# Four chained attention layers on one core: the first layer's second feed-forward product written in rows, its residual on GpSimd, a transposition left out, and new orders and PSUM banks

## The chip, the core and the metric

The kernel runs on one NeuronCore of one Trainium2 chip. The metric is device time in microseconds (us) from launch to end. The engines are named as the profile names them: PE is TensorE (PEld its weight loads), DVE is VectorE, ACT is ScalarE, POOL is GpSimd, and SP issues the DMAs.

## The reference

128 sequences of 64 tokens with 128 features pass through four layers one after the other; each layer also reads a context of the same shape. Layers 0 and 1 have 16 heads of 8 features and a feed-forward part of 512; layer 2 is a gate; layer 3 has 16 heads of 64 features.

```python
# layer 0 (causal, strictly below the diagonal; first row's attention is zero)
x = layer_norm(x + attention(x, ctx) @ Wo + bo, ln1_g, ln1_b)
x = layer_norm(x + (relu(x @ W1 + b1) @ W2 + b2), ln2_g, ln2_b)
# layer 1 (no norms)
x = x + attention(x, ctx) @ Wo + bo
x = x + gelu(x @ W1 + b1) @ W2 + b2
# layer 2: after its three iterations only the last routing counts
gate = sigmoid(text_proj @ Wg_t + (routing * vision) @ Wg_v + bg)
x = layer_norm(x + gate * routing * vision, gamma, beta)
# layer 3
x = x + attention(rms_norm(x) @ wq, ctx @ wk, ctx @ wv) @ wo
```

## The kernel before

The 128 sequences are cut into 16 groups of 8, so a group has 512 tokens. Every group takes the same steps, and a step is one kind of work with its indices: `S.1.0` is the scores of layer 1, first four sequences (a quad). Each of the engines PE, ACT, DVE and POOL has its own list of steps, in which the steps of neighbouring groups are interleaved: while group g is in layers 0 and 1, group g-1 is in layers 2 and 3, and the products of the context for layer 3 fill in. The lists are the tables `PLANS` (one for the first group, the second, the middle ones, the last but one and the last); the number behind a step only gives its place. Each engine works through its list strictly in order, and a step waits on semaphores for its inputs and for its PSUM bank. There are 8 banks; `BANKS` says for each group and tile which one, and a tile waits until the tile that held its bank before has been read out.

The steps that matter here, with their engine:

- attention of layers 0 and 1: `S` (PE, scores into four banks), `max` (DVE), `shift` (PE, subtracts the maxima), `exp` (ACT), `sum` (DVE, with a reciprocal), `norm` (POOL, divides), `PT` (PE, four transpositions), `probT` (ACT, out of PSUM), `O` (PE), `ctx` (DVE), `o` (PE, output product). Layer 3 has the same with a 3 behind the name, and `out3` as its output product.
- layer 0 behind the attention: `attout.0` (DVE, residual, into `z[0]`, tokens in the partitions), `stats.0` (DVE), `rstd.0` (POOL), `z.0` (DVE, normalizes `z[0]`), `lnF.0` (PE, four transpositions to features in the partitions), `ln_out.0` (ACT, scale and bias, into `x1T[0]`), `h.0.0` to `h.0.3` (PE), `relu` (ACT, into `hT[0]`, which lies in the tile `room`), `f.0.0` to `f.0.3` (PE, the second feed-forward product, `W2_0` stationary, result with features in the partitions), `ffn.0` (DVE, adds bias and residual), `lnT.1` (PE, four transpositions back to tokens), `stats.1`, `rstd.1`, `z.1` (the latter reading the transposed rows in PSUM), `lnF.1`, `ln_out.1`.
- layer 2: `ffn.1`, `agree` (DVE), `ag` (PE), `amax`, `route`, `gate_pre`, `gp` (PE), `gate`, `vis_route`, `fuse` (DVE), `lnT.2`, `stats.2`, `z.2`, `lnF.2`, `yn`, `yn_low` (DVE), and then `q3.0` to `q3.7`.
- the context's products `k3.0` to `k3.7` and `v3.0` to `v3.7` need only the context. Each is three passes of 512 columns; they may stand anywhere ahead of `S3` and are what PE does while others work.

All of PE's products go through one helper (line 775), all of its transpositions through another (line 784), so rows of the profile are told apart by the names of tiles. In these rows a 32-bit product is two instructions, a transposition one. `cst` holds the identity, `wt` the weights.

Of the kernel before, what the change touches and what calls it, by code (L numbers as in the profile page):

```python
# [36 lines left out]
for _n, _w in [("W1_0", 512), ("W2_0", 512), ("W1_1", 512), ("W2_1", 512), ("wo3", 1024)]:  # L37
# [22 lines left out]
            k3.0@47.7038 v3.5@47.8346 lnF.0@49.2666 h.0.0@49.6616 h.0.2@50.6300 h.0.1@51.3697 f.0.0@51.6349  # L60
            h.0.3@53.7060 f.0.1@55.7402 f.0.2@56.8570 f.0.3@56.9451 v3.2@57.3867 lnT.1@58.5411 lnF.1@63.4254
            q.1@65.2031 S.1.0@65.5433 shift.1.0.3@66.1208 shift.1.0.0@66.6723 k3.5@67.5333 shift.1.0.1@68.9726
            shift.1.0.2@70.9232 v3.6@72.7421 k3.1@77.7189 PT.1.0.3@77.9647 PT.1.0.0@78.1573 PT.1.0.1@79.5369
            PT.1.0.2@80.0380 S.1.1@81.2070 shift.1.1.1@82.3234 shift.1.1.3@83.2682 shift.1.1.0@83.4502
            shift.1.1.2@86.3345 O.1.0@87.0144 PT.1.1.1@87.1879 PT.1.1.0@87.3286 PT.1.1.3@87.3984 PT.1.1.2@87.8689
            O.1.1@88.3121 o.1@89.6424 h.1.3@90.1382 h.1.0@90.2882 h.1.1@92.1638 h.1.2@92.3455 f.1.0@97.2596
            f.1.1@98.0677 f.1.2@98.5410 f.1.3@101.2150 k3.4@105.3820 ag@110.3410 k3.7@113.5220 gp@114.1320
            v3.4@115.8820 k3.3@116.5880 v3.7@116.6470 v3.1@117.1190 v3.0@119.6770 v3.3@119.8970 lnT.2@123.3730
            lnF.2@125.7290 q3.3@127.5660 q3.6@129.1610 q3.4@130.6100 q3.5@131.0950 q3.1@131.5740 q3.2@133.3160
            q3.7@137.5670 q3.0@137.6160 rows@138.2340 S3.0@138.9690 shift3.0.0@139.6870 S3.1@139.9590  # L70
            shift3.0.1@140.5950 shift3.1.1@143.8110 shift3.1.0@144.1230 PT3.0.0@144.3720 PT3.0.1@146.2250
            S3.2@146.3050 O3.0@148.4840 PT3.1.0@148.8260 shift3.2.1@149.7340 PT3.1.1@152.7200 S3.3@153.3430
            shift3.2.0@153.6090 out3.0@154.6540 shift3.3.0@154.6870 O3.1@158.5370 shift3.3.1@159.2370 PT3.2.0@159.6410
            PT3.2.1@161.6710 O3.2@166.0900 out3.1@167.0310 out3.2@168.7080 PT3.3.0@170.6680 PT3.3.1@173.1100
# [20 lines left out]
            xT@0.0830 c_low@5.7942 vis@7.2429 km.0@7.7559 max.0.0.2@10.4701 max.0.0.1@12.2139 max.0.0.0@17.5183
            max.0.0.3@17.9223 sum.0.0.2@18.2376 sum.0.0.1@18.5873 sum.0.0.0@23.8796 sum.0.0.3@25.2451 vm.1@26.9244
            vm.0@27.7141 max.0.1.2@28.2200 max.0.1.0@28.7110 max.0.1.3@29.6108 max.0.1.1@29.6665 sum.0.1.2@30.7272
            sum.0.1.0@35.0450 sum.0.1.1@36.4969 sum.0.1.3@37.7857 ctx.0.0@38.5368 km.1@38.9244 ctx.0.1@42.6665
            attout.0@45.1699 stats.0@47.7312 z.0@49.1375 ffn.0@50.4525 stats.1@51.3407 z.1@54.6162 gv@61.4227
            max.1.0.3@65.3608 max.1.0.0@67.6190 max.1.0.1@68.5224 max.1.0.2@69.2027 sum.1.0.3@70.0014  # L100
            sum.1.0.0@72.2020 sum.1.0.1@73.3369 sum.1.0.2@75.1011 max.1.1.1@81.2071 max.1.1.3@82.5729
            max.1.1.0@83.7178 sum.1.1.1@83.8741 max.1.1.2@83.9913 sum.1.1.0@84.5737 sum.1.1.3@84.6310
            sum.1.1.2@86.1615 ctx.1.0@88.4768 ctx.1.1@89.0130 attout.1@90.3650 ffn.1@101.5840 agree@103.0840
            amax@105.6070 gate_pre@107.7790 vis_route@114.4510 fuse@115.9130 stats.2@117.7280 z.2@120.1610
            y_gamma@120.1870 y_beta@123.7170 yn@125.7410 yn_low@128.0070 rms_own@133.4290 rms_rows@134.7070
            max3.0.0@137.0440 max3.0.1@140.4200 max3.1.0@142.3560 max3.1.1@142.4520 sum3.0.0@142.7800
            sum3.0.1@144.4930 sum3.1.0@147.4130 sum3.1.1@148.0980 max3.2.1@149.3270 max3.2.0@150.4440
            max3.3.0@155.8160 sum3.2.0@156.3040 max3.3.1@158.5320 sum3.2.1@160.4570 sum3.3.0@168.1020
            sum3.3.1@178.2410 out@184.4920""",
        "POOL": """  # L110
            xb@-12.1049 norm.0.0.2@8.2378 norm.0.0.1@13.3061 norm.0.0.0@14.2602 norm.0.0.3@46.8903 norm.0.1.2@48.4059
            norm.0.1.0@48.5641 norm.0.1.1@50.3335 norm.0.1.3@51.8452 rstd.0@52.7550 rstd.1@57.1924 norm.1.0.3@58.6287
            norm.1.0.0@62.2580 norm.1.0.1@65.9049 norm.1.0.2@66.2225 norm.1.1.1@75.5817 norm.1.1.0@76.9864
            norm.1.1.3@80.1260 norm.1.1.2@90.5376 rstd.2@115.4910 rms@122.6100 norm3.0.0@130.0440 norm3.0.1@131.2600
            norm3.1.0@136.2610 norm3.1.1@140.1310 norm3.2.0@155.7750 norm3.2.1@158.0290 norm3.3.0@168.0720
            norm3.3.1@173.9130""",
    },
    1: {
        "PE": """
# [1449 lines left out]
```

## Time and profile before

| | us |
|---|---|
| runs shown | 1482.91, 1483.3, 1477.45 (median 1482.91) |
| span of the profiled execution | 1479.9 |
| PE busy in it | 1400.7 |
| DVE, ACT, POOL busy | 1069.0, 961.1, 504.4 |
| mean granted PE clock | 0.988 |

The profile gives the span of its execution, from the first to the last instruction, and no time of its own around it; the median of the runs lies 3.0 above that span. A busy time is the union of an engine's instructions. A mean duration of a product contains the latency of its end, which overlaps with the next one, so what a product costs in a stream is read from the distance between starts.

### The profile page before, as it was taken

How to read it: one execution, taken by the hardware profiler on the slowest of the kernel's cores; microseconds unless marked ns; L12 is line 12 of the kernel's file. 1: busy time of each engine (PE TensorE's matmuls, PEld its weight loads, DVE VectorE, ACT ScalarE, POOL GpSimd, SP SyncE). 2: the span in 40 equal slices, each digit the busy share in tenths (PEclk: the TensorE clock that was granted, in tenths of full speed). 3: DMA queues.
4: the chain of work that ended last, by engine and by line, in shares of the span. 5: the costliest groups of instructions: out<-in, count | busy, mean ns of one | idle time of the engine just before them, and what ended most of it. 6: DMA issues, size and time to landing. Idle time of an engine off the chain costs nothing.

```text
span 1479.9 us, 48812 instructions
## 1 busy us (share of the span) xinstructions
PE 1400.7 (95%) x20359; PEld 1034.4 (70%) x20359; DVE 1069.0 (72%) x2647; ACT 961.1 (65%) x1879; POOL 504.4 (34%) x539
## 2 busy tenths in 40 slices
PE   5789999999999999999999999999999999999987
PEld 3456766767677676767768676776867767686756
DVE  6477768677786867778676776867678686777743
ACT  4255767667676766767577676767757676666755
POOL 3131513325243341513324251332524234151402
PEclk9889999999999999999999999999999999999999
DMA  4000000000000000000000000000000000000000
GB/s 146 15 2 2 4 22 3 23 1 17 9 3 24 2 24 2 17 9 3 23 2 24 2 3 22 3 23 2 17 8 3 23 17 9 2 10 1 3 8 10
DMA packets 27798, 20.01 MB, mean 14 GB/s; under 512 B 1088, under 2 KB 27200, under 8 KB 27328
## 3 DMA queue, kind: packets, MB, share of 16 engines
q1 hardware_dynamic: 27584, 16.90, 3.9%
q8 instruction: 166, 2.72, 0.8%
q14 instruction: 48, 0.39, 0.1%
HBM read 12.70 MB, written 4.19 MB: 11 GB/s over the span
## 4 chain that ended last, share of the span: by engine, by line
PE 77%; DVE 12%; ACT 4%; POOL 4%; issue 3%; DMA 0%; SPq 0%; POOLq 0%; DVEq 0%; ACTq 0%
PE bank L775 63%; PE bank L784 13%; ACT prob L1154 2%; DVE sums L1490 1%; POOL rstd L1214 1%; DVE z L1401 1%; ACT probT L1086 1%; POOL prob L1227 1%; DVE stats L1386 1%; DVE half_ctx L1355 1%; DVE negmax L1484 1%; POOL prob L1207 1%; DVE negmax L1336 1%; DVE aT L1362 1%; DVE amax L1414 1%
## 5 line engine op out<-in xcount | busy, mean ns | idle before, releaser
L1207 POOL TENSOR_TENSOR prob<-prob,rinv 128x512 f32<-128x512 f32 x256 | 261.5, 1043 | 327.2 <-DVE rinv L1343 326.6
L784 PE MATMUL bank<-cst,prob 128*128 128x128 f32 x1536 | 208.6, 276 | 12.0 <-POOL prob L1227 6.1
L1227 POOL TENSOR_TENSOR prob<-prob,rinv 128x512 f32<-128x512 f32 x128 | 132.6, 1043 | 222.6 <-DVE rinv L1494 222.1
L784 PEld LDWEIGHTS bank<-cst,prob 128*128 128x128 f32 x1536 | 172.6, 141 | 47.9 <-issue 37.6
L1086 ACT ACTIVATE probT<-bank 128x512 f32<-128x512 f32 x256 | 140.1, 602 | 97.5 <-PE bank L784 94.9
L1079 ACT ACTIVATE prob<-bank 128x512 f32<-128x512 f32 x256 | 141.8, 603 | 73.7 <-PE bank L775 73.4
L1336 DVE TENSOR_REDUCE negmax<-bank 128x8 bf16<-128x512 f32 x256 | 161.3, 682 | 35.7 <-PE bank L775 35.7
L1341 DVE TENSOR_REDUCE sums<-prob 128x8 f32<-128x512 f32 x256 | 167.4, 654 | 19.7 <-ACT prob L1079 19.2
L775 PE MATMUL bank<-negmax,ident_b 128*128 128x512 bf16 x384 | 125.4, 389 | 8.0 <-DVE negmax L1336 4.2
L1154 ACT ACTIVATE prob<-bank,rms_rows 128x256 f32<-128x256 f32 x256 | 105.9, 481 | 37.3 <-PE bank L775 37.3
L775 PEld LDWEIGHTS bank<-wt,Q 128*128 128x128 f32 x1024 | 121.7, 192 | 7.9 <-issue 5.9
L775 PE MATMUL bank<-room,wt 128*128 128x512 f32 x256 | 123.4, 603 | 0.0
L775 PE MATMUL bank<-wt,Q 128*128 128x128 f32 x1024 | 122.9, 276 | 0.0
L1211 POOL TENSOR_TENSOR var_eps<-mv,ln_eps 128x4 f32<-128x4 f32 x48 | 14.6, 305 | 286.3 <-DVE mv L1391 286.3
L1484 DVE TENSOR_REDUCE negmax<-bank 128x8 bf16<-128x512 f32 x128 | 82.7, 660 | 27.3 <-PE bank L775 27.2
L1490 DVE TENSOR_REDUCE sums<-prob 128x8 f32<-128x512 f32 x128 | 85.5, 668 | 19.1 <-ACT prob L1154 18.6
L1167 ACT ACTIVATE Q<-bank 128x512 f32<-128x512 f32 x128 | 75.2, 605 | 37.1 <-PE bank L775 36.9
L1131 ACT ACTIVATE K<-bank 128x512 f32<-128x512 f32 x128 | 74.5, 613 | 35.1 <-PE bank L775 35.0
L1162 ACT ACTIVATE prob3T<-bank 128x512 f32<-128x512 f32 x128 | 76.8, 608 | 27.5 <-PE bank L784 26.7
L1136 ACT ACTIVATE V<-bank 128x512 f32<-128x512 f32 x128 | 71.6, 604 | 30.4 <-PE bank L775 30.2
L775 PE MATMUL bank<-room 32*128 32x128 f32 x2048 | 72.9, 280 | 15.7 <-ACT prob L1079 10.5
L1355 DVE TENSOR_SCALAR half_ctx<-bank,cst,vec 128x126 f32<-128x126 f32 (+1 forms) x128 | 46.2, 403 | 57.3 <-PE bank L775 57.2
(168 smaller groups left out, 2982.4 us busy)
## 6 DMA issues: line engine op xcount, KB each, us to landing
x_in<-in_x SPq DMA_DIRECT2D x16, 256.0 KB, 3.0
c_in<-in_ctx SPq DMA_DIRECT2D x16, 256.0 KB, 3.3
out<-y SPq DMA_DIRECT2D x16, 256.0 KB, 2.3
Q<-in_split_weights SPq DMA_DIRECT2D x1, 1536.0 KB, 9.1
wt<-in_weights SPq DMA_DIRECT2D x1, 1024.0 KB, 10.7
wt<-in_weights SPq DMA_DIRECT2D x1, 640.0 KB, 6.1
wt<-in_weights SPq DMA_DIRECT2D x4, 128.0 KB, 10.3
cst<-in_constants SPq DMA_DIRECT2D x1, 229.0 KB, 2.6
```

Of the source, the lines that this page charges most:

```text
L775: return nc.tensor.matmul(o, lhsT, rhs, start=start, stop=stop, skip_group_check=True)
L784: last = nc.tensor.transpose(o[:, k * P:(k + 1) * P], src(k), ident)
L1079: nc.scalar.activation(prob[l][:, t].rearrange("p c k -> p (c k)"), bank(g, "S", l, u, t)[:, :], ACT.Exp, scale=SCALE8).then_inc(exp_ready ...
L1086: nc.scalar.activation(probT[:, t].rearrange("p s q -> p (s q)"), bank(g, "PT", l, u, t)[:, :], ACT.Identity).then_inc(probT_ready.sem, 1)
L1154: last = nc.scalar.activation(prob3[:, m % 2, :, i, :].rearrange("p (t e) k -> p t e k", e=2)[:, :, e, :], bank(g, "S3", m, e)[:, 256 * i: ...
L1162: nc.scalar.activation(prob3T[:, 4 * h:4 * h + 4, :].rearrange("p j q -> p (j q)"), bank(g, "PT3", m, h)[:, :], ACT.Identity).then_inc(pro ...
L1207: nc.gpsimd.tensor_tensor(pr, pr, ri, ALU.mult).then_inc(norm_ready.sem, 1)
L1227: nc.gpsimd.tensor_tensor(pr, pr, ri, ALU.mult).then_inc(norm3_ready.sem, 1)
L1336: nc.vector.tensor_reduce(negmax[l][:, t, :], bank(g, "S", l, u, t)[:, :].rearrange("p (c k) -> p c k", c=8), AX.X, ALU.max, negate=True). ...
L1341: nc.vector.tensor_reduce(sums[l][:, t, :], prob[l][:, t], AX.X, ALU.add).then_inc(sum_ready.sem, 1)
L1484: nc.vector.tensor_reduce(negmax3[:, m % 2, e, :], bank(g, "S3", m, e)[:, :].rearrange("p (c k) -> p c k", c=8), AX.X, ALU.max, negate=Tru ...
L1490: nc.vector.tensor_reduce(sums3[:, m % 2, 4 * h:4 * h + 4].rearrange("p j i -> p (j i)"), prob3[:, m % 2, 4 * h:4 * h + 4].rearrange("p j ...
```

## The change

`f.0` now has `hT[0]` stationary and `W2_0` moving: 16 products of 128 columns in place of 4 of 512, and the result comes out with tokens in the partitions. So `lnT.1` is gone; `stats.1` and `z.1` read `z[0]` in SBUF. The residual is what `lnF.0` transposes, without scale and bias; a new POOL step `res` multiplies `z[0]` by the scale and adds bias plus `b2_0`, both spread over the rows once at the start (`g1_rows`, `b1_rows`). To make space for these, `w_text`, `w_gate`, `gamma` and `beta` now lie in columns of `wt` whose weights have been used by then; the loads of `gamma` and `beta` wait for that. All orders and all banks are new.

```diff
+        w_text, w_gate, gamma, beta = w("WtT"), w("WgtT"), w("Wv0"), w("Wv1")
...
+            sp.wait_ge(low_v, 1)
             sp.dma_start(gamma[:, :], gamma_rows).then_inc(rest_loaded, 16)
             sp.dma_start(beta[:, :], beta_rows).then_inc(rest_loaded, 16)
...
-                    pe.wait_ge(*(ffn_ready(g, 0) if n == 1 else fused_ready(g)))
-                    src = x1T[0] if n == 1 else x2T
-                    transpose4(bank(g, "lnT", n), lambda k: src[:, k * P:(k + 1) * P]).then_inc(lnT_filled.sem, 1)
+                    pe.wait_ge(*fused_ready(g))
+                    transpose4(bank(g, "lnT", n), lambda k: x2T[:, k * P:(k + 1) * P]).then_inc(lnT_filled.sem, 1)
...
-                    mm(bank(g, "f", l)[:, :], w(f"W2_{l}", j * P), hT[l][:, j, :], start=(j == 0), stop=(j == FT - 1))\
-                        .then_inc(ffn_step.sem, 1)
+                    if l == 0:
+
+                        for k in range(CH):
+                            last = mm(bank(g, "f", 0)[:, k * P:(k + 1) * P], hT[0][:, j, k * P:(k + 1) * P], w("W2_0", j * P),
+                                      start=(j == 0 and k == 0), stop=(j == FT - 1))
+                        last.then_inc(ffn_step.sem, 1)
+                    else:
+                        mm(bank(g, "f", 1)[:, :], w("W2_1", j * P), hT[1][:, j, :], start=(j == 0), stop=(j == FT - 1))\
+                            .then_inc(ffn_step.sem, 1)
...
-                mm(text_bank[:, 3 * P:4 * P], bo_columns, ident, start=False).then_inc(text_filled, 1)
+                for i, columns in enumerate((bo_columns, g1_columns, b1_columns)):
+                    last = mm(rows_bank[:, i * P:(i + 1) * P], columns, ident, start=(i == 0))
+                last.then_inc(text_filled, 1)
...
+                elif kind == "res":
+                    pool.wait_ge(*lnF_filled(g, 0))
+                    nc.gpsimd.tensor_tensor(z[0][:, :, :], z[0][:, :, :], g1_rows[:, :].unsqueeze(1).broadcast_to([P, CH, P]),
+                                            ALU.mult).then_inc(scaled_ready.sem, 1)
+                    pool.wait_ge(*scaled_ready(g))
+                    nc.gpsimd.tensor_tensor(z[0][:, :, :], z[0][:, :, :], b1_rows[:, :].unsqueeze(1).broadcast_to([P, CH, P]),
+                                            ALU.add).then_inc(residual_ready.sem, 1)
...
+                    if l == 0:
+                        dve.wait_ge(*residual_ready(g))
+                        nc.vector.tensor_tensor(z[0][:, :, :], bank(g, "f", 0)[:, :].rearrange("p (c f) -> p c f", c=CH),
+                                                z[0][:, :, :], ALU.add).then_inc(ffn_ready.sem, 1)
```

The rows below are from the built programs; a row is one instruction or a run of like ones, and the line numbers of the two programs differ. First PE in the first group, from `lnF.0` to `S.1.0`; `x1T,wt` is `h.0`, `room,wt` or `wt,room` is `f.0`, `cst,x1T` is `lnT.1`, `xT,wt` and the three passes behind it are the second group's `q.0` and `k.0`, `causal_rows` and the `room` row behind it its `S.0.0`, `x2T,wt` is `q.1`, the last row `S.1.0`. Before:

```order
L784 MATMUL bank<-cst,z 128x128 x4
...
L775 MATMUL bank<-room,wt 128x512 x3
...
L784 MATMUL bank<-cst,x1T 128x128 x4
...
L775 MATMUL bank<-xT,wt 128x512
L784 MATMUL bank<-cst,z 128x128 x4
L775 MATMUL bank<-causal_rows,causal_pick 128x8x32 x8
L775 MATMUL bank<-room 128x2x64 x16
L775 MATMUL bank<-x2T,wt 128x512
L775 MATMUL bank<-room 128x2x64 x16
```

And now:

```order
L764 MATMUL bank<-cst,z 128x128 x4
L755 MATMUL bank<-x1T,wt 128x512 x4
L755 MATMUL bank<-wt,room 128x128 x16
L755 MATMUL bank<-xT,wt 128x512
...
L755 MATMUL bank<-causal_rows,causal_pick 128x8x32 x8
L755 MATMUL bank<-room 128x2x64 x16
L764 MATMUL bank<-cst,z 128x128 x4
L755 MATMUL bank<-x2T,wt 128x512
L755 MATMUL bank<-negmax,ident_b 128x512 x4
L755 MATMUL bank<-room 128x2x64 x16
```

`f.0` is 16 products, `lnT.1` is gone, and `S.0.0` of the second group has moved in front of `lnF.1` (the second `cst,z`).

Next PE in the first group's layer 1, right behind the last row above: `negmax` rows are shifts, the sets of three passes are `k3` and `v3`, `cst,prob` is `PT`, `room 128x2x64` is `S.1.1`. Before:

```order
L775 MATMUL bank<-negmax,ident_b 128x512 x3
...
L775 MATMUL bank<-negmax,ident_b 128x512
L784 MATMUL bank<-cst,prob 128x128 x16
L775 MATMUL bank<-room 128x2x64 x16
```

And now:

```order
L755 MATMUL bank<-negmax,ident_b 128x512 x2
...
L755 MATMUL bank<-negmax,ident_b 128x512 x2
L755 MATMUL bank<-room 128x2x64 x16
...
L764 MATMUL bank<-cst,prob 128x128 x4
```

`S.1.1` stood behind the sixteen transpositions of the first quad and stands ahead of them now; the same has been done with `S.0.1`.

Last PE in the last group's layer 3: `K,Q` is `S3` (32 of them one step, 64 two), `cst,prob` is `PT3`, `prob3T,V` is `O3`, `wt,Q` is `out3`. Before:

```order
L775 MATMUL bank<-K,Q 64x64 x64
L775 MATMUL bank<-negmax,ident_b 128x512 x4
L784 MATMUL bank<-cst,prob 128x128 x8
L775 MATMUL bank<-K,Q 64x64 x32
L775 MATMUL bank<-prob3T,V 64x64 x32
```

And now:

```order
L755 MATMUL bank<-K,Q 64x64 x64
L755 MATMUL bank<-negmax,ident_b 128x512 x3
L755 MATMUL bank<-K,Q 64x64 x32
L755 MATMUL bank<-negmax,ident_b 128x512
L755 MATMUL bank<-K,Q 64x64 x32
L764 MATMUL bank<-cst,prob 128x128 x8
```

All four `S3` of the last group now stand in front of its first transpositions.

## Rows read from the trace of the kernel before

**Rows 1.** The page's first line.

```profile
span 1479.9 us, 48812 instructions
```

**Rows 2.** Busy time by stage; columns: length, each engine's busy time (instructions), granted clock, DMA.

```profile
0.00:100.00 100.00, 68.17 (x671) 45.32 (x672) 59.90 (x163) 38.99 (x67) 30.48 (x37) 0.90 0.20 60
100.00:200.00 100.00, 94.89 (x1383) 66.91 (x1383) 73.31 (x175) 65.51 (x126) 31.90 (x34) 0.98 0.04 10
200.00:1300.00 1100.00, 1075.66 (x15787) 798.01 (x15790) 831.14 (x2057) 747.35 (x1469) 387.63 (x412) 1.00 0.04 11
...
1400.00:1480.00 80.00, 65.01 (x921) 51.26 (x919) 31.66 (x74) 41.49 (x85) 15.44 (x17) 0.93 0.03 8
sum 1480.00, PE 1400.67 PEld 1034.44 DVE 1068.96 ACT 961.07 POOL 504.40; mean PE 280.13 PEld 206.89 DVE 213.79 ACT 192.21 POOL 100.88
```

**Rows 3.** What PE waited for from 200 to 1300: us, times, longest.

```profile
PE bank L775 <- ACT prob L1079: 10.2, 13, 1.1
...
PE bank L784 <- DVE z L1401: 2.5, 10, 0.8
```

**Rows 4.** PE in order of time, middle of the run: start, length, work, count.

```profile
658.10 3.60 PE L775 MATMUL bank<-x1T,wt 128*128 128x512 f32 x8
661.53 0.60 PE L784 MATMUL bank<-cst,z 128*128 128x128 f32 x4
661.97 3.60 PE L775 MATMUL bank<-room,wt 128*128 128x512 f32 x8
...
702.45 3.73 PE L775 MATMUL bank<-wt,Q 128*128 128x128 f32 x32
706.01 3.22 PE L784 MATMUL bank<-cst,prob 128*128 128x128 f32 x28
```

**Rows 5.** From `o.0` to `lnF.0` in the same turn, in order of time.

```profile
649.21 1.05 PE L775 MATMUL bank<-wt,aT 128*128 128x128 f32 x8
650.21 0.68 DVE L1437 TENSOR_TENSOR room<-room,vis_route 128x512 f32<-128x512 f32 x1
650.81 0.68 DVE L1369 TENSOR_TENSOR z<-bank,xb 128x512 f32<-128x512 f32 x1
655.10 1.12 DVE L1401 TENSOR_SCALAR z<-z,mv,rstd 128x128 f32<-128x128 f32 x4 [0.91 <-POOL rstd L1214]
656.36 0.63 PE L784 MATMUL bank<-cst,z 128*128 128x128 f32 x4 [0.16 <-DVE z L1401]
```

**Rows 6.** POOL's addition of the same form as `res`, grouped over the run.

```profile
L1197 POOL TENSOR_TENSOR xb<-x_in,bo_rows 128x512 f32<-128x512 f32 x16 | 20.5, 1284 | 13.0 <-DVE bg_half L1285 13.0
```

**Rows 7.** The first group, in order of time: `S.0.1`, `z.0`, `lnF.0`, `lnF.1`, `S.1.0`, `S.1.1`, `o.1`.

```profile
29.06 0.40 PE L775 MATMUL bank<-causal_rows,causal_pick 32*128 32x256 bf16 x8
...
46.69 2.05 DVE L1401 TENSOR_SCALAR z<-z,mv,rstd 128x128 f32<-128x128 f32 x4 [0.84 <-POOL rstd L1214]
48.89 0.80 PE L784 MATMUL bank<-cst,z 128*128 128x128 f32 x4 [3.89 <-DVE z L1401]
66.32 1.09 PE L784 MATMUL bank<-cst,z 128*128 128x128 f32 x4 [2.77 <-DVE z L1401]
72.55 1.62 PE L775 MATMUL bank<-room 32*128 32x128 f32 x32 [1.79 <-ACT room L1069]
84.28 1.17 PE L775 MATMUL bank<-room 32*128 32x128 f32 x32 [1.05 <-ACT probT L1086]
97.72 1.10 PE L775 MATMUL bank<-aT,wt 128*128 128x512 f32 x2 [0.86 <-DVE aT L1362]
```

**Rows 8.** The last group: `lnT.2`, first `q3`, `rows`, first `PT3`.

```profile
1431.18 0.70 PE L784 MATMUL bank<-cst,x2T 128*128 128x128 f32 x4 [3.54 <-DVE x2T L1444]
...
1439.65 0.47 PE L775 MATMUL bank<-yn_high,w_high 128*128 128x512 f32 x1 [2.38 <-DVE yn_low L1466]
...
1445.24 0.28 PE L775 MATMUL bank<-rms_own,cst 128*128 128x8 f32 x2
...
1452.65 2.09 PE L784 MATMUL bank<-cst,prob 128*128 128x128 f32 x8 [2.19 <-POOL prob L1227]
```

More of the change, by code:

```diff
@@ L60 @@
[L60 to L74, printed above, removed]
@@ L94 @@
-        "DVE": """
[L95 to L109, printed above, removed]
@@ L110 @@
-        "POOL": """
[L111 to L116, printed above, removed]
+            xT@-900.000 cT@-899.000 q.0@-898.000 vis@-123.302 k.0@-83.649 v.0@-51.015 S.0.0@-34.793
@@ new lines @@
+            h.1.2@87.789 h.1.3@87.818 f.1.0@95.642 f.1.1@95.661 f.1.2@95.662 f.1.3@95.663 ag@98.733 v3.7@99.988
+            gp@100.714 k3.3@101.821 k3.4@101.822 v3.4@102.743 v3.1@102.904 k3.7@103.614 v3.3@104.121 lnT.2@107.671
+            lnF.2@112.021 q3.3@114.673 q3.2@115.685 q3.5@115.753 q3.0@115.836 q3.1@116.924 q3.6@118.243 q3.4@118.244
+            q3.7@120.422 S3.0@122.324 rows@125.274 shift3.0.0@125.777 S3.1@126.062 shift3.0.1@126.336
+            shift3.1.1@128.096 shift3.1.0@128.858 S3.2@130.330 PT3.0.0@131.823 PT3.0.1@132.129 S3.3@133.607
@@ new lines @@
+            v3.6@101.739 k3.0@103.212 v3.5@103.440 k3.4@103.799 v3.7@103.800 k3.3@104.105 v3.1@105.140 k3.5@105.141
+            v3.4@105.142 k3.6@105.537 v3.0@105.538 v3.3@105.680 lnT.2@105.792 lnF.2@112.605 q3.4@117.691 q3.1@118.381
+            q3.0@119.114 q3.5@119.790 q3.7@120.566 q3.2@120.760 q3.3@121.287 q3.6@122.245 rows@126.018 S3.1@126.019
+            S3.0@126.781 shift3.0.0@127.069 shift3.0.1@129.795 shift3.1.0@130.380 shift3.1.1@132.639 S3.2@133.534
+            PT3.0.0@136.640 PT3.0.1@137.504 S3.3@138.355 O3.0@139.085 shift3.2.0@139.314 PT3.1.1@140.366
@@ new lines @@
+            v3.3@99.498 k3.0@101.475 k3.6@101.650 v3.5@101.651 k3.5@102.480 v3.1@102.482 k3.3@102.990 v3.2@103.362
+            v3.4@103.467 k3.7@103.666 v3.7@103.667 lnT.2@106.651 k3.4@107.705 lnF.2@113.809 q3.1@114.526 q3.3@115.022
+            q3.0@115.055 q3.2@115.114 q3.7@115.882 q3.4@116.451 q3.6@119.390 q3.5@119.501 S3.0@121.192 rows@123.221
+            shift3.0.1@123.335 S3.1@126.693 shift3.0.0@129.390 shift3.1.0@131.140 shift3.1.1@132.357 S3.3@132.358
+            PT3.0.1@134.688 PT3.0.0@134.753 S3.2@135.146 O3.0@137.252 shift3.2.0@137.266 PT3.1.0@140.116
@@ new lines @@
+            ag@137.023 v3.7@137.832 k3.5@139.771 gp@139.772 v3.0@146.199 k3.4@146.201 v3.3@147.296 v3.1@148.041
+            k3.7@150.094 lnT.2@151.078 v3.6@151.079 v3.2@159.371 k3.3@162.585 v3.4@163.295 k3.0@164.110 lnF.2@165.141
+            v3.5@165.867 q3.7@166.761 q3.3@167.078 q3.0@168.022 q3.6@168.134 q3.2@170.938 q3.1@171.845 q3.4@172.419
+            q3.5@173.484 rows@175.014 S3.0@177.078 S3.1@180.141 shift3.0.1@181.808 shift3.0.0@183.088
+            shift3.1.1@183.321 S3.2@183.492 shift3.1.0@183.792 S3.3@184.601 PT3.0.1@184.655 PT3.0.0@192.045
@@ L373 @@
     },
 }
-TURN = 89.4057
+TURN = 85.718
 TILES = """
@@ L1398, in step @@
                     dve.wait_ge(*rstd_ready(g, n))
-                    rows = bank(g, "lnT", n)[:, :].rearrange("p (c f) -> p c f", c=CH) if n else z[0]
+                    rows = bank(g, "lnT", 2)[:, :].rearrange("p (c f) -> p c f", c=CH) if n == 2 else z[0]
                     for k in range(CH):
```

570 lines of the change are left out of this document (284 added, 286 removed).

## The prediction

> **What bounds the kernel now.** I read the page first, for the span [rows 1], then the busy time by stage. In the sum of the stages PE is busy 1400.67 of 1480 us and no other engine comes near it [rows 2], so PE's list decides, and a change pays only by PE work that it removes or PE idle time that it fills. The stages differ. From 200 to 1300 us PE is busy 1075.66 of 1100 at a granted clock of 1.00: only 24.3 us are left there. The first 100 us hold 31.8 us of idle PE at a clock of .90, the last 80 us 15.0 at .93, and 100 to 200 us another 5.1 [rows 2]. The reader is to see that the first 100 and the last 80 us, an eighth of the span, hold 46.8 of the 79.3 us that PE idles.
>
> Then the waits of PE in the steady part: the largest is for an exponential, 10.2 us in 13 waits, so once per turn (the stretch in which one group's steps stand in the lists) and .78 long; the next is `lnF.0` for `z`, 2.5 us in 10 [rows 3]. The remaining 11.6 of the 24.3 us are smaller waits. Last the timelines of the first and the last group, which show each wait at its place [rows 7, 8].
>
> **Layer 0 in rows, on PE.** The old `f.0` starts at 661.97; the eight instructions of `h.0`, of the same shape, take 3.43 us from start to start (658.10 to 661.53) [rows 4]. The new one is 32 instructions of 128 columns. The nearest rows are those of `out3`, `wt,Q`: 32 of 128 columns in 3.56 us (702.45 to 706.01) [rows 4], so 3.56, +.13. `lnT.1` took what four transpositions take, .44 (661.53 to 661.97) [rows 4]. Net -.31 per group, -5 over 16. The bounds: the new form could be no dearer than the old, -.44 per group or -7. At the other end `o.0`, also 128 columns in eight instructions, shows 1.05 us [rows 5], .131 each with the latency of its end in it; 32 of them make 4.2, which is +.3 per group or +5. I take 3.56, since it is a start-to-start distance of a stream of the same form and count.
>
> Here the Trainium skill speaks against the change: "TensorE: Matmul & The Clock Gate", section "Back-to-back issue gap", gives some 81 ns for a pair of weight load and product at 128 columns and 131 ns at 512, so a column would cost 2.5 times as much in short products. The row does not show that here: .111 for 128 columns against .429 for 512 is the same per column. By the page's ratio, as an estimate, `f.0` would take 8.5 us.
>
> **The residual on POOL.** `res` is two operations, each like the addition `xb` at 1284 ns in the mean [rows 6], so 2.57 us. It may start when `lnF.0` is through, some .6 us after 656.36 [rows 5], and must be done when `f.0` is, at 661.97 + 3.6 = 665.5 [rows 4]; that leaves 5.9 us of slack if POOL is free at once, less what `rstd.2` of the neighbouring group, now ahead of it, holds back. Cover: `lnF.0`, `h.0` and `f.0` on PE. I cost it at 0. Without the cover `ffn.0`, then `stats.1`, `rstd.1`, `z.1` and `lnF.1` would be late, at most 2.6 us per turn. DVE loses nothing: `ffn.0` remains one pass over 512 columns, and `z.1` now reads SBUF as `z.0` does (1.12 [rows 5]).
>
> **Orders and banks in the steady part.** The exponential that `S.1.0` waits for held its bank. In the new tables the bank's last tile, an `S3` scores tile, stands four or five steps back on PE rather than two, so most of the 10.2 us [rows 3] should go. But other places got tighter. Two shifts of layer 3 now stand nearer to their maxima, `ag` has one product in front rather than several, and on DVE the chain `attout.0`, `stats.0`, `z.0`, `lnF.0` has changed neighbours: `vis_route` stood ahead of `attout.0` (650.21, .68 [rows 5]); now `vis_route`, a gating product, the transposed copy of `x` and `fuse` stand between `stats.0` and `z.0`, in the .91 that `z.0` waits for `rstd.0` anyway [rows 5], and the previous group's `out` has gone in front of the gate's first step. Queued behind a late `z.0` are `lnF.0`, `ln_out.0` and all of `h.0`. Against that stand ten products of the context between `o.0` and `lnF.0`, where there were eight and `lnT.2`; one is .70 long (see `q3` below). Bounds: all of the exponential's wait goes and nothing comes, -10; two new waits of .8 per turn in place of the one, +10. I see no reason for either end and take 0.
>
> **The first 200 us.** All from [rows 7]. At the start `text` and the two new row tiles are four more PE passes and three more copies ahead of the first `q.0`: +1.4, as an estimate. `S.0.1` (29.06) now goes ahead of the sixteen transpositions of the first quad, so its maxima and exponentials start sooner by about that many transpositions, 16 x .11 = 1.8, and the copies in between: -3. `z.0` took 2.05 there beside POOL's `xb`, against 1.12 in the steady part [rows 5]; `xb` has moved: -.9. `lnF.1` waited 2.77 for `z.1`; `lnT.1` is gone from that chain (.44), `z.1` reads SBUF, and the second group's `S.0.0` fills what remains: -2. `S.1.1` starts 11.7 after `S.1.0` (84.28 and 72.55), behind sixteen transpositions and a wait of 1.05, and now stands ahead of them; the second quad's chain to `o.1` (97.72, wait .86) thus starts earlier, of which the waits and the transpositions come back: -4. With small things, -8. The bounds: the 3.89 in front of `lnF.0` stays a wait in either program, and if the new idle places eat the gains, 0; if the waits named here (2.77, 1.79, 1.05, .86) all go with the transpositions and the copies on top, -13. The loads of `gamma` and `beta`, now behind a wait on SP, are needed only by `z.2`'s successors and cost nothing unless loads queued behind them on SP are late; that is the second group's input, wanted late in the first group's stretch.
>
> **The last 80 us.** All from [rows 8]. `lnT.2` waits 3.54 for `fuse`; five context products now stand between `gp` and `lnT.2`, 3.5 us at .70 each (eight `q3` from 1439.65 to 1445.24 are 5.59). That is not all gain, since they are missing before `gp`: between `f.1` and the first `q3` stand 14 such products instead of 12, so the chain hides 1.4 us more, and with the wait of 2.38 shortened I take -2. Four `S3` ahead of the first `PT3` fill its wait of 2.19 for `norm3`, and the third and fourth quad's maxima and exponentials start earlier: -4, about the wait and as much again down the chain. Sum -6, with bounds of -1 (only the two extra products) and -9 (3.54 + 2.38 + 2.19, and 1 more).
>
> **Sum.** -5 + 0 - 8 - 6 = -19. The profiled execution spans 1479.9 [rows 1], so 1461 in a span; the median of the runs stands 3.0 above it, so 1464.
>
> **The rivals.**
> - *The steady waits go too.* `S.1.0` no longer waits, and the new neighbours are covered: another -10 from the exponential and half of the other 14 us, -18 in all: 1446. For it: PE's steady list has only to lose waits, not work. Against: DVE and ACT are busy three quarters of that stage [rows 2], so something is always nearly late.
> - *Only waits changed places.* PE's work falls by 5, the ends' gains stay at their lower bounds (0 and -1), the steady part gives +1: 1478, no change. For it: PE's list at the ends is bound by chains through DVE, ACT and POOL, and a step moved forward pushes another back.
> - *Slower: `lnF.0` late in each turn.* The steps named above stand ahead of `z.0` on DVE, .68 and more each [rows 5]; two of them beyond the .91 make `z.0` late. It decides once `lnF.0` waits 19/14 = 1.4 us longer per turn (no gain left) and is measurably slower from 1.9 us. At 3 us, +42 - 19: about 1506. Against: ten products of .70 in front of `lnF.0` give 7 us for `attout.0` to `z.0`, which took 5.4 from 650.81 to its end [rows 5].
> - *Short products don't overlap.* The eight of `o.0` last 1.05, .16 more than eight times .111 [rows 4, 5]; if each of the 32 of `f.0` kept such an end of .16 to itself, it would cost .27, 8.7 in all: +5.3 in place of +.13 in each of 16 groups, +82 - 19, about 1546. Against: the rows of `wt,Q` [rows 4], where 32 such products follow each other at .111.
>
> By the section of the Trainium skill named above, on "TensorE: Matmul & The Clock Gate", this last one would be the case.
>
> **How the numbers follow.** A measurement of this kernel tells about .5% from no change, 7.4 us. The forecast, 1464, has .60, with its own range of 1452 to 1475 (the bounds of the three terms, not all at once). The rival with vanishing waits has .14, the exchange of waits .15, the late `lnF.0` .08, the short products .03. Faster by over .5% (under 1475.5) are the first two, .74; same .15; slower .11. The range from 1446 to 1481 takes in the forecast, the exchange, and half of the first rival: about .82.
>
> **What the profile would show.** Right: `f.0` as 32 instructions of 128 columns with .11 from start to start, no transposition of `x1T`; `lnF.0` of the first group some 3 us earlier than 48.89, `lnF.1` 5 earlier than 66.32, `S.1.1` far ahead of 84.28, `o.1` 5 to 9 earlier than 97.72; PE's idle time from 200 to 1300 still 15 to 35 us, with the exponential's wait ahead of `S.1.0` gone and others in its place; the last group's first `PT3` with little wait. Wrong: `lnF.0` waiting over 1.5 us in the steady turns, `ffn.0` waiting for POOL, a pitch of `f.0` well above .11, or a third of the first 200 us idle as before.

## The result, and the profile after

| | us | runs |
|---|---|---|
| before | 1481.3 median | 1477.5 to 1483.3 |
| after | 1430.9 median | 1430.1 to 1432.4 |

The ratio is 0.966 (95% interval 0.965 to 0.968): 50 us faster, where 19 were forecast and the range ended at 1446. The profiled execution spans 1428.6. Its busy time by stage (columns as in [rows 2]):

```profile
0.00:100.00 100.00, 77.91 (x887) 53.70 (x890) 70.56 (x189) 49.57 (x85) 37.17 (x43) 0.97 0.19 60
100.00:200.00 100.00, 98.92 (x1388) 75.18 (x1372) 79.99 (x211) 65.95 (x129) 38.36 (x41) 1.00 0.04 10
200.00:1250.00 1050.00, 1040.82 (x15695) 802.85 (x15697) 803.89 (x1985) 726.84 (x1433) 412.56 (x425) 1.00 0.04 11
...
1350.00:1428.60 78.60, 66.51 (x1086) 51.51 (x1079) 36.25 (x83) 44.92 (x92) 17.58 (x19) 0.99 0.03 9
sum 1428.60, PE 1381.62 PEld 1058.75 DVE 1066.08 ACT 957.45 POOL 548.97; mean PE 276.32 PEld 211.75 DVE 213.22 ACT 191.49 POOL 109.79
```

Two things are to be seen against [rows 2]. PE idles 47.0 us instead of 79.3. And PE is busy 19.1 us less, although the form of `f.0` and the lost transpositions were forecast at only 5: the granted clock is .97, 1.00 and .99 at the ends, where it was .90, .98 and .93. Where the 51 us of span lie is read from the starts of `o.1`, PE's output product of layer 1, which each group has once. Of before, groups 1, 13 and 15 (group 0 is in [rows 7]):

```profile
184.14 1.10 PE L775 MATMUL bank<-aT,wt 128*128 128x512 f32 x2 [0.39 <-DVE aT L1362]
...
1238.36 1.10 PE L775 MATMUL bank<-aT,wt 128*128 128x512 f32 x2 [0.39 <-DVE aT L1362]
...
1410.19 1.10 PE L775 MATMUL bank<-aT,wt 128*128 128x512 f32 x2 [0.38 <-DVE aT L1362]
```

Of after, groups 0, 1, 13 and 15:

```profile
84.55 1.10 PE L755 MATMUL bank<-aT,wt 128*128 128x512 f32 x2
...
162.76 1.02 PE L755 MATMUL bank<-aT,wt 128*128 128x512 f32 x2
...
1198.61 1.02 PE L755 MATMUL bank<-aT,wt 128*128 128x512 f32 x2
...
1365.11 1.10 PE L755 MATMUL bank<-aT,wt 128*128 128x512 f32 x2 [0.39 <-DVE aT L1363]
```

The distances between them, and to both ends of the span:

| stretch | before | after | change |
|---|---|---|---|
| start to `o.1` of group 0 | 97.72 | 84.55 | -13.2 |
| to `o.1` of group 1 | 86.42 | 78.21 | -8.2 |
| twelve turns, to group 13 | 1054.22 | 1035.85 | -18.4 |
| two turns, to group 15 | 171.83 | 166.50 | -5.3 |
| to the end | 69.71 | 63.49 | -6.2 |

The second line holds some work that has moved into the first (`S.0.1` of group 1 now stands ahead of group 0's `o.1`). The first is from one execution: in e7 and e11 below, which share the first group with after, that `o.1` comes at 86.6, so 11.1 to 13.2 is safer. What PE waited for from 200 to 1250 us, after:

```profile
PE bank L755 <- issue: 6.3, 19, 1.1
PE bank L755 <- ACT prob L1142: 0.9, 1, 0.9
PE bank L764 <- issue: 0.6, 2, 0.4
PE bank L755 <- DVE yn_low L1471: 0.3, 1, 0.3
```

All waits for other engines that came once per turn are gone, those of [rows 3] and these two of before (200 to 1300 us):

```profile
PE bank L784 <- POOL prob L1227: 3.1, 12, 0.3
PE bank L775 <- ACT probT L1086: 2.8, 12, 0.2
```

What is left is "issue", idle time for which the profile shows no cause (2.1 us in 6 before). Now `f.0` and `res` in a middle turn, in order of time on PE, POOL and DVE (`wt,room` is `f.0`, cut in two by an `lnF.2`; the POOL rows are `res`; the DVE row is `ffn.0`):

```profile
630.48 1.05 PE L755 MATMUL bank<-wt,room 128*128 128x128 f32 x8
631.37 0.60 PE L764 MATMUL bank<-cst,z 128*128 128x128 f32 x4
631.81 2.84 PE L755 MATMUL bank<-wt,room 128*128 128x128 f32 x24
634.41 0.48 PE L755 MATMUL bank<-c_high,w_high 128*128 128x512 f32 x1
```

```profile
627.96 1.27 POOL L1206 TENSOR_TENSOR z<-z,g_rows 128x512 f32<-128x512 f32 x1
629.31 1.27 POOL L1209 TENSOR_TENSOR z<-z,b_rows 128x512 f32<-128x512 f32 x1
```

```profile
634.69 0.69 DVE L1380 TENSOR_TENSOR z<-bank,z 128x512 f32<-128x512 f32 x1 [0.48 <-PE bank L755]
```

`f.0` takes .89 and 2.60 from start to start, 3.49 for 32 instructions (3.56 forecast). `res` ends at 630.6, four us before `ffn.0`, which waits for PE alone. The first group after, to be held against [rows 7]:

```profile
26.34 0.40 PE L755 MATMUL bank<-causal_rows,causal_pick 32*128 32x256 bf16 x8
...
45.47 1.08 PE L764 MATMUL bank<-cst,z 128*128 128x128 f32 x4 [2.95 <-DVE z L1406]
47.51 2.90 PE L755 MATMUL bank<-x1T,wt 128*128 128x512 f32 x3 [0.96 <-ACT x1T L1081]
...
60.73 1.17 PE L755 MATMUL bank<-room 32*128 32x128 f32 x32 [1.79 <-DVE room L1319]
61.85 0.65 PE L764 MATMUL bank<-cst,z 128*128 128x128 f32 x4
...
66.36 1.17 PE L755 MATMUL bank<-room 32*128 32x128 f32 x32
...
70.42 1.17 PE L755 MATMUL bank<-room 32*128 32x128 f32 x32
```

`lnF.0` is 3.4 earlier, `lnF.1` 4.5 and without a wait of its own (the 1.79 just before it belongs to `S.0.0` of the second group, which waits for its own input in `room`), `S.1.1` follows `S.1.0` by 4.1 instead of 11.7. The last group, beside [rows 8]: `lnT.2`, the first `q3`, the first `PT3`.

```profile
1384.78 0.63 PE L764 MATMUL bank<-cst,x2T 128*128 128x128 f32 x4 [1.46 <-DVE x2T L1449]
...
1392.81 0.47 PE L755 MATMUL bank<-yn_high,w_high 128*128 128x512 f32 x1 [1.69 <-DVE yn_low L1471]
...
1405.77 0.63 PE L764 MATMUL bank<-cst,prob 128*128 128x128 f32 x4 [0.28 <-POOL prob L1222]
```

### The profile page after: what moved, and what is told of

Same layout as the page of the kernel before. It is cut to its first block, busy times and chain, and to the rows that moved or that the text cites. A ratio compares the mean times of both kernels' runs of the same rounds, so it can differ in the third digit from the quotient of the medians.

```text
span 1428.6 us, 49510 instructions
## 1 busy us (share of the span) xinstructions
PE 1381.6 (97%) x20683; PEld 1058.8 (74%) x20683; DVE 1066.1 (75%) x2651; ACT 957.4 (67%) x1879; POOL 549.0 (38%) x571
## 4 chain that ended last, share of the span: by engine, by line
PE 90%; DVE 5%; issue 2%; ACT 2%; POOL 1%; DMA 0%; SPq 0%; DVEq 0%; ACTq 0%; POOLq 0%
PE bank L755 75%; PE bank L764 15%; DVE negmax L1337 1%; DVE negmax L1489 1%; DVE sums L1495 1%; POOL prob L1195 0%; ACT probT L1074 0%; POOL rstd L1202 0%; DVE z L1406 0%; DVE stats L1391 0%; ACT prob L1142 0%; DMA vec<-in_vectors 0%; ACT prob L1067 0%; DVE sums L1342 0%; DVE half_ctx L1356 0%
## 5 line engine op out<-in xcount | busy, mean ns | idle before, releaser
L1195 POOL TENSOR_TENSOR prob<-prob,rinv 128x512 f32<-128x512 f32 x256 | 266.8, 1063 | 276.2 <-DVE rinv L1344 276.1
L764 PE MATMUL bank<-cst,prob 128*128 128x128 f32 x1536 | 216.8, 276 | 2.3 <-POOL prob L1222 1.1
L1222 POOL TENSOR_TENSOR prob<-prob,rinv 128x512 f32<-128x512 f32 x128 | 131.8, 1042 | 213.9 <-DVE rinv L1499 213.8
L1337 DVE TENSOR_REDUCE negmax<-bank 128x8 bf16<-128x512 f32 x256 | 158.9, 675 | 35.0 <-PE bank L755 34.9
L1067 ACT ACTIVATE prob<-bank 128x512 f32<-128x512 f32 x256 | 147.5, 602 | 43.1 <-PE bank L755 41.7
L755 PE MATMUL bank<-negmax,ident_b 128*128 128x512 bf16 x384 | 132.6, 383 | 3.5 <-DVE negmax L1337 1.9
L755 PE MATMUL bank<-wt,Q 128*128 128x128 f32 x1024 | 125.9, 276 | 0.0
L1155 ACT ACTIVATE Q<-bank 128x512 f32<-128x512 f32 x128 | 70.5, 602 | 44.7 <-PE bank L755 44.7
L1489 DVE TENSOR_REDUCE negmax<-bank 128x8 bf16<-128x512 f32 x128 | 81.5, 669 | 21.9 <-PE bank L755 21.6
L1134 ACT ACTIVATE Q<-bank 128x512 f32<-128x512 f32 x128 | 71.5, 598 | 18.9 <-PE bank L755 16.7
L755 PEld LDWEIGHTS bank<-K,Q 64*64 64x64 f32 x4096 | 66.4, 134 | 22.6 <-issue 17.8
L755 PEld LDWEIGHTS bank<-prob3T,V 64*64 64x64 f32 x4096 | 66.8, 134 | 20.7 <-issue 15.1
L755 PE MATMUL bank<-prob3T,V 64*64 64x64 f32 x4096 | 76.1, 221 | 5.5 <-issue 4.7
## 6 DMA issues: line engine op xcount, KB each, us to landing
wt<-in_weights SPq DMA_DIRECT2D x4, 128.0 KB, 10.4
```

The source lines that it names most:

```text
L755: return nc.tensor.matmul(o, lhsT, rhs, start=start, stop=stop, skip_group_check=True)
L764: last = nc.tensor.transpose(o[:, k * P:(k + 1) * P], src(k), ident)
L1067: nc.scalar.activation(prob[l][:, t].rearrange("p c k -> p (c k)"), bank(g, "S", l, u, t)[:, :], ACT.Exp, scale=SCALE8).then_inc(exp_ready ...
L1195: nc.gpsimd.tensor_tensor(pr, pr, ri, ALU.mult).then_inc(norm_ready.sem, 1)
L1222: nc.gpsimd.tensor_tensor(pr, pr, ri, ALU.mult).then_inc(norm3_ready.sem, 1)
L1337: nc.vector.tensor_reduce(negmax[l][:, t, :], bank(g, "S", l, u, t)[:, :].rearrange("p (c k) -> p c k", c=8), AX.X, ALU.max, negate=True). ...
```

## The experiments

Medians of four runs (ten for e5). The runs of before measured beside them had medians of 1481.6 to 1482.7; those of after were taken apart, so an experiment on the changed kernel is set against their 1430.1 to 1432.4 (median 1430.9).

**e1 and e5: the form without the orders.** The changed code gets `PLANS`, `TURN` and `BANKS` of before, without `lnT.1`. Only the place of `res` had to be chosen. The middle groups' list of POOL, e1 and then e5:

```diff
-            norm.0.1.0@14.7383 norm.0.1.3@17.7426 norm.0.1.1@20.4264 rstd.0@25.8453 res@34.3140 rstd.1@34.3150 norm.1.0.3@63.5011
+            norm.0.1.0@14.7383 norm.0.1.3@17.7426 norm.0.1.1@20.4264 rstd.0@25.8453 res@28.0353 rstd.1@34.3150 norm.1.0.3@63.5011
```

> The changed code (f.0 in rows, res on GpSimd, no lnT.1, shared columns) with the orders and banks of the kernel before; res stands right ahead of rstd.1. Theory A (the form is worth its 5 us of PE work and a shorter chain in the first group; the rest of the 50 us comes from orders and banks): 1472 to 1477 us, and the wait of S.1.0 for the exponential stays at about .8 per turn. Rival B (the form itself pays in every turn, because lnF.1 and what is behind it come earlier): 1445 to 1455, and that wait is gone.

1526.7 us, ratio 1.030 (1.028 to 1.032): neither theory. POOL of e1 in a middle turn, with the neighbour's `rms` ahead of `res`, and DVE's `ffn.0`:

```profile
683.41 0.20 POOL L1239 TENSOR_TENSOR ms_eps<-msum,rms_eps 128x4 f32<-128x4 f32 x1 [7.58 <-ACT z L1137]
683.69 1.01 POOL L1241 TENSOR_TENSOR rms<-ms_eps,half 128x4 f32<-128x4 f32 x1
684.66 1.29 POOL L1232 TENSOR_TENSOR z<-z,g_rows 128x512 f32<-128x512 f32 x1
```

```profile
687.40 0.69 DVE L1406 TENSOR_TENSOR z<-bank,z 128x512 f32<-128x512 f32 x1 [4.25 <-POOL z L1235]
```

POOL stood 7.58 us in front of `rms`, though `res` could have run. `ffn.0` came late, the bank of `f.0` was not free, and PE, whose next product wanted that bank, waited 26.1 us in 13 turns. This is the lack of cover of the prediction, from a step ahead of `res` rather than from `res` itself.

> As e1 (the changed code, orders and banks of before), but res stands on POOL directly behind rstd.2 of the neighbouring group and ahead of its rms, which in e1 held it back until the squares were in. Theory A (the place of res on POOL made the 45 us of e1; the form itself is worth its 5 us and a little of the first group's chain): 1473 to 1479 us, and the 26 us of waits for ffn.0's consumers are gone. Rival B (rows do not fit the old orders at all, since DVE's steps behind ffn.0 wait for POOL in any place): 1490 or more.

1480.2 us, ratio 0.999 (0.998 to 1.001): the form alone can't be told from no change. `o.1` of group 13 is at 1234.83, and from group 1 on each turn is .23 shorter, near the .31 forecast. But the wait for the exponential stands as before (10.4 us in 13), and the last stretch, at a clock of .89 in this execution, gave back 2 of the 3 us. So theory A holds in its mechanism (PE's 26 us of waits for `ffn.0` are gone), but its size was missed: 1480.2 lies outside its 1473 to 1479.

**e2: another bank for `S.1.0`.** From `S.1.0.3` on, two banks change places in each middle turn; e1 otherwise.

```diff
...
+            if name == "S.1.0.3" and 2 <= group <= 13:
+                a, b = BANK[group][name], last[group + 1]
+                now[a], now[b] = now[b], now[a]
+            if name == "S.0.0.3":
+                last[group] = BANK[group][name]
+            new[group][name] = now[BANK[group][name]]
...
```

> As e1, and in the twelve middle turns the fourth tile of S.1.0 takes the bank of S.0.0.3 of the next group in place of that of S.0.0.2 (whose exponential is later); PT3.0.0 takes the other. Nothing else differs. Theory A (the wait for the exponential is a matter of that one bank and nothing else ends late there): 9 us below e1, PE idle from 200 to 1300 down by 9. Rival B (another wait, of a shift or a transposition behind S.1.0, takes its place): within 2 us of e1.

1537.4 us, 10.7 above e1. My premise was wrong: in the middle turns ACT takes the exponential of `S.0.0.3` last, so the swap went to a later bank. The wait became 21.2 us in 12, 2.0 at most, from 9.6 in 12 in e1. Read the other way round it says the same thing: two exponentials later made the wait .97 longer per turn and cost .89, so little of it was absorbed.

**e7: the late bank, in the changed kernel.** The same edit with `S.1.0.0` and `S.0.0.2`, groups 3 to 12.

> The changed kernel, with all its orders, but in ten middle turns S.1.0 takes the bank of S.0.0.2 of the next group, whose exponential comes late, in place of the one that rows had; S3.3 gets the other. Theory A (in the kernel before, such a bank cost PE its wait of .8 per turn, and freeing it gave that back): a wait of .8 to 1.2 us ahead of S.1.0 appears in ten turns, 1439 to 1443 us. Rival B (ACT catches up or later waits shrink by as much): 1431 to 1433.

1439.0 us (1437.5 to 1443.1), 8 above after. Its waits of PE from 200 to 1250 us begin with

```profile
PE bank L776 <- ACT prob L1088: 9.6, 10, 1.0
```

and its ten turns, from `o.1` of group 3 to that of 13, take 868.77 us against 861.43. Theory A: with all of the new orders in place, one bank of one tile is worth .73 of its wait of .96 per turn.

**e3, e4, e8 and e12: idle products.** Products whose result nobody reads, written into a tile's own bank before it waits for its input. No step moves. e3 (on before; the others differ in the list):

```diff
+            FILL = {("lnF", 0, 0): 15, ("h", 0, 0, 0): 3, ("lnF", 1, 0): 10, ("S", 1, 0, 0): 6,
+                    ("lnT", 2, 15): 13, ("q3", 4, 15): 9, ("PT3", 0, 1, 15): 8}
+
+            def fill(kind, index, g, o):
+                for _ in range(FILL.get((kind, *index, g), 0)):
+                    mm(o[:, :], w_high[:, 0:P], c_high[:, g % 2, :])
...
```

> The kernel before, with idle products that nobody reads written into a tile's own bank ahead of its wait: 15 ahead of lnF.0, 3 ahead of h.0.0, 10 ahead of lnF.1, 6 ahead of S.1.0 in the first group, 13, 9 and 8 ahead of lnT.2, the first q3 and the first PT3 of the last. Each is about .23 us, and together they are some 15 us more PE work, placed in waits. Theory A (part of the 50 us is PE's granted clock, which falls after these waits: .90 in the first 100 us and .93 in the last 80): 1470 to 1474 us, clock .97 or more in the first 100 us. Rival B (these stretches hang on chains through DVE, ACT and POOL, so PE's rate does not matter): 1479 to 1484, with the clock higher all the same.

1472.7 us, ratio 0.994 (0.993 to 0.996): theory A, 9 us less time with 64 products more. At some .23 each they are about 15 us of work, yet PE's busy time rises only from 1400.7 to 1405.7: the rest of its work ran faster. The granted clock is the last column but two of these rows, of before:

```profile
50.00:60.00 10.00, 9.35 (x17) 4.14 (x17) 0.00 (x0) 4.11 (x7) 0.00 (x0) 0.70 0.10 28
60.00:70.00 10.00, 6.99 (x58) 4.68 (x58) 5.05 (x17) 3.20 (x5) 1.22 (x2) 0.83 0.00 0
70.00:80.00 10.00, 7.36 (x46) 3.76 (x44) 7.30 (x16) 4.21 (x7) 2.04 (x2) 0.66 0.00 0
```

and of e3:

```profile
50.00:60.00 10.00, 9.33 (x28) 4.58 (x27) 2.40 (x6) 4.39 (x7) 0.35 (x1) 1.00 0.18 52
60.00:70.00 10.00, 9.39 (x74) 6.27 (x73) 7.04 (x21) 4.44 (x7) 1.22 (x2) 1.00 0.00 0
70.00:80.00 10.00, 7.96 (x70) 4.95 (x70) 7.67 (x17) 6.13 (x13) 4.05 (x4) 1.00 0.01 2
```

From `o.0` (44.47) to `o.1` (92.67) of the first group e3 takes 48.2 us, before 55.7 (42.04 to 97.72). The products behind a wait, `x1T,wt`, took .91 each in before (six in 5.46, from 50.65) and .45 elsewhere (eight in 3.60 [rows 4]): PE ran them at 1.2 instead of 2.4 GHz. The Trainium skill ("TensorE: Matmul & The Clock Gate", section "Part 1: The HAM clock gate") says that the clock has these two levels and follows how busy PE has been of late; these rows agree.

> The changed kernel with 11 such idle products ahead of the first group's lnF.0 and 3 ahead of its first h.0: no step is moved. Theory A (the clock of .77 and .89 from 40 to 60 us costs what it shows): 2.5 to 3.5 us below the changed kernel, 1427 to 1428.5. Rival B (the chain sets the pace there): 1430 to 1432.

1425.2 us (1423.9 to 1426.4), ratio 0.962 (0.960 to 0.964): 5.7 below after, more than A forecast, and the fastest version found. In the profiled execution `o.1` of group 0 is 1.4 us earlier than in after (83.17) and that of group 15 4.1 (1361.04); the code between is the same in both, and no run shows what the rest came from.

> As e4, and besides 7 idle products ahead of the second group's S.0.0 and 3 ahead of q.1 in the first group, where e4 still waited 1.8 and 1.0 us and showed a clock of .90 and .76 from 50 to 70 us, and 3 ahead of lnT.2 in the last group. Theory A (clock): 1.5 to 3 us below e4's 1425.2, with the clock 1.00 from 40 to 70 us. Rival B: 1425 to 1427.

1427.5 us (1427.0 to 1429.0): not faster than e4, although the clock is 1.00 in the first 100 us.

> As e4, and besides 7 idle products ahead of the second group's S.0.0 and 3 ahead of q.1 in the first group; nothing in the last group, where e8 had 3 more. Theory A (e8's loss against e4 came from its three products in the last group): 1422 to 1424. Rival B (a lead at the start is not kept through the steady turns): 1425 to 1428.

1426.6 us (1425.8 to 1427.8): in rival B's range. `o.1` of group 0 comes 1.5 us earlier than in e4 (81.71, 83.17), that of group 15 only .3 (1360.73, 1361.04). That the turns eat a lead isn't shown by this. From `o.1` of group 1 to that of group 15 the same code takes 1199.1 us in e4, 1200.2 in e12 and up to 1203.4 (e10) in the eight profiled executions that share it, and the runs of e4 and e12 overlap. What holds is that the further idle products brought no measurable gain.

**e6, e9 and e10: moves of the first group taken back.** Steps of `PLANS[0]` (in e6 one of `PLANS[1]` too) get other numbers. e9, on PE and ACT (e10 the same with `S.0.1` behind `PT.0.0`; e6 both, and `S.0.0` of the second group behind `lnF.1`):

```diff
-            shift.1.0.3@68.379 k3.1@70.980 shift.1.0.0@71.447 shift.1.0.2@71.772 S.1.1@71.773 k3.5@73.459
+            shift.1.0.3@68.379 k3.1@70.980 shift.1.0.0@71.447 shift.1.0.2@71.772 S.1.1@79.4632 k3.5@73.459
...
-            exp.1.0.0@65.759 K3.6@66.996 exp.1.0.2@67.841 K3.1@67.842 probT.1.0.3@70.820 exp.1.1.1@70.822
+            exp.1.0.0@65.759 K3.6@66.996 exp.1.0.2@67.841 K3.1@67.842 probT.1.0.3@70.820 exp.1.1.1@79.5661
...
```

> The changed kernel with three of its order changes of the first group taken back: S.0.1 behind the transpositions of the first quad, S.0.0 of the second group behind lnF.1, S.1.1 (with its shifts and v3.6) behind the transpositions PT.1.0, exponentials on ACT to match. Theory A (the prediction's terms for these moves, 3 + 2 + 4, and no more): 1438 to 1441 us. Rival B (they are worth more, as waits they bring lower PE's clock behind them): 1443 to 1450. Rival C (the first group hangs on other chains): 1431 to 1434.

1442.5 us (1440.7 to 1443.8), 11.6 above after, between the ranges of A (to 1441) and B (from 1443); `o.1` of group 0 is 15 us later (99.61) and the clock of the first 100 us .90.

> The changed kernel with only one move of e6 taken back: S.1.1 of the first group, its shifts and v3.6 behind the transpositions PT.1.0. Theory A (the prediction's term): 4 us, 1434 to 1436. Rival B (most of e6's 11.6 us): 1438 or more. Rival C: nothing, 1430 to 1432.

1438.2 us (1436.2 to 1439.8): 7.3 above after where A said 4, in B's range.

> The changed kernel with only S.0.1 of the first group and its shifts behind the transpositions PT.0.0. Theory A (the prediction's term): 3 us, 1433 to 1435. Rival B (it costs more, since PE's clock falls in the waits that it brings, .67 from 30 to 40 us in e6): 1436 to 1439.

1436.6 us (1435.3 to 1438.4): 5.7 above after, in B's range and nearly twice the term. The cost goes on behind the wait. Of e10, 30 to 40 and 50 to 60 us, where the clock of after is 1.00 and .89:

```profile
30.00:40.00 10.00, 7.33 (x128) 5.42 (x127) 7.04 (x15) 4.07 (x8) 4.03 (x4) 0.84 0.01 3
50.00:60.00 10.00, 8.18 (x25) 4.55 (x26) 1.31 (x4) 3.80 (x6) 2.53 (x2) 0.66 0.01 2
```

**e11: the last group's `S3` taken back.**

```diff
-            shift3.1.1@183.321 S3.2@183.492 shift3.1.0@183.792 S3.3@184.601 PT3.0.1@184.655 PT3.0.0@192.045
+            shift3.1.1@183.321 S3.2@192.0451 shift3.1.0@183.792 S3.3@206.5061 PT3.0.1@184.655 PT3.0.0@192.045
```

> The changed kernel with the last group's S3.2 behind PT3.0.0 and S3.3 behind PT3.1.0, as in the kernel before. Theory A (the prediction's term): 4 us, 1434 to 1436, with a wait of about 2 us ahead of the first PT3. Rival B (the end hangs on POOL and ACT alone): 1430 to 1432.

1440.2 us (1439.4 to 1441.2): neither theory, 9.3 above after instead of 4. The first `PT3` and two later steps, then the ten us that hold most of them:

```profile
1408.24 2.09 PE L764 MATMUL bank<-cst,prob 128*128 128x128 f32 x8 [2.19 <-POOL prob L1222]
...
1414.42 1.03 PE L755 MATMUL bank<-negmax,ident_b 128*128 128x512 bf16 x2 [2.17 <-DVE negmax L1489]
...
1420.91 0.39 PE L755 MATMUL bank<-negmax,ident_b 128*128 128x512 bf16 x1 [1.38 <-DVE negmax L1489]
```

```profile
1408.00:1418.00 10.00, 7.59 (x144) 5.87 (x145) 2.84 (x6) 2.84 (x7) 3.18 (x4) 0.53 0.01 2
```

The wait of 2.19 is back to the hundredth. Eight transpositions then last 2.09 instead of 1.1, the clock is .53, and two more waits follow. By `o.1` of group 15 this execution is 2.5 us behind after; the rest, 7.7, lies in the end.

The 2.5 can't come from the edit, which touches the last group alone, and it shows the price of the clock with no order changed. From 24 to 63.5 us PE keeps within .1 us of after; then `S.1.0` of the first group, 1.17 us long in after, takes 2.01, and `o.1` of group 0 comes at 86.58 instead of 84.55. From 60 to 70 us, after and then e11:

```profile
60.00:70.00 10.00, 7.50 (x83) 4.33 (x83) 9.03 (x19) 5.45 (x9) 0.55 (x1) 1.00 0.01 2
```

```profile
60.00:70.00 10.00, 8.20 (x77) 4.84 (x77) 7.18 (x15) 4.18 (x7) 0.56 (x1) 0.66 0.00 0
```

## Why the prediction was wrong

**Form, -5.** Right in its mechanism: .23 per turn in e5, 3.49 us per `f.0`, no transposition. The rival of short products that don't overlap falls; a column costs the same in 128 as in 512. By the ratio of the Trainium skill's "TensorE: Matmul & The Clock Gate", section "Back-to-back issue gap", `f.0` would have taken 8.5 us, as an estimate; the rows of this case differ. `res` is hidden, with three to four us to spare in the middle turns, but only in its place: behind `rms` it makes 45 us (e1).

**Orders and banks in the steady part, taken as 0: the first step that failed.** The twelve turns gave 18.4 us, of which the form explains 3. By these rows, before and after, PE's idle time in them fell from 23.4 to 9.2 us (15 to 35 were forecast from 200 to 1300 us):

```profile
184.14:1238.36 1054.22, 1030.83 (x15266) 766.81 (x15267) 794.28 (x1958) 716.53 (x1404) 375.54 (x397) 1.00 0.04 12
```

```profile
162.76:1198.61 1035.85, 1026.67 (x15526) 792.00 (x15525) 791.37 (x1956) 715.93 (x1408) 409.72 (x422) 1.00 0.04 12
```

I had set a gain of ten against new waits that a walk through the lists seemed to show, and took the middle. No such wait came: the shifts of layer 3, `ag` and `lnF.0` don't wait in the rows of after. (The walk was also wrong in a place: `fuse` stood between `stats.0` and `z.0` before, too.) That the exponential's wait would go was right, but by a wrong reason. By the lists the old bank's last tile was `S.0.0.2` of the next group, and its last step on PE stood four places ahead of `S.1.0` and not two, just where that of the new tile, one of `S3.0`, stands now. What differs is ACT, which reads the new tile earlier; e2, whose tile stood earlier on PE and later on ACT, made the wait longer. The bank of `S.1.0` alone is worth .73 per turn (e7, turns in the trace). That would be 8.8 in twelve; it is a size and not the old bank itself, whose wait was .78 and not .96. The waits for `norm3`, `probT` and `z`, 8.4 in about twelve turns, are gone too, against 4.8 more "issue"; these were not taken back one by one, so their share, some 4 to 7 us, is read from the waits and not tested. The rival of waits that vanish, at .14, named the mechanism.

**The first 200 us, -8: the second step that failed, by its size.** The places were right: `lnF.0` and `lnF.1` came as forecast (3.4 and 4.5 us earlier against 3 and 5). Behind them the terms were too small: `o.1` of group 0 came 11.1 to 13.2 earlier and not 5 to 9, and the stretch to that of group 1 is another 8.2 shorter. I priced each move by its wait and by the work it passes, 3 for `S.0.1` and 4 for `S.1.1`; taken back they cost 5.7 and 7.3. What was left out stood in [rows 2]: a granted clock of .90. Behind some of its waits PE ran at the lower clock, so these cost more than their length (e10 and e11); two executions of the same first group, told apart in the rows by the clock alone, are 2.0 us apart at `o.1` of group 0 (after, e11). By the rows, .10 under 1.00 over 100 us is 20 us at the lower level, up to 10 us of PE work; over both ends the change went from some 18 us so lost to 4, as an estimate, which fits the 14 of the 19 us of PE busy time that the form doesn't explain. e3 shows it without any order: it fills waits and takes 9 us off the kernel before.

**The last 80 us, -6.** 6.2 came in the profiled execution; six others of the same last group (e4, e6, e7, e9, e10, e12) take 63.5 to 65.1 us for this stretch, so 4.6 to 6.2. That the sum fits is in part luck. `lnT.2` and the first `q3` still wait 1.46 and 1.69, 2.8 less than before. The move of `S3`, forecast at 4, is worth 9.3 by itself (6.1 to 7.7 of it in this stretch), and e11 shows three waits and a clock of .53 in its place. The two make more than came; what stands against them no run shows.

**The sum.** The 3.0 us between span and median was too much: 1.5 in after (1430.12 for a span of 1428.6). With it the terms give some 1462; the 31 us that are missing lie in the two steps above and not here.

**Slower, `lnF.0` late.** Fell: it doesn't wait in the middle turns.

What stays open: which edits make the second group's 8.2 us and the 4.5 of group 14's turn, the unexplained "issue" time, what in the last group stands against the move of `S3`, and where the rest of e4's gain comes from.
